# A graph attention kernel: the key/value table as two float32r parts for the one-hot fetch, and a shorter last step

**Trace summary.** One profiled execution on the slowest core, in us unless ns is written; L12 is line 12 of the kernel. 1 busy time (PEld: TensorE's weight loads), 2 busy tenths in 40 slices (PEclk: granted clock), 3 DMA queues, 4 the chain that ended last, 5 costly groups with the idle time before them and its releaser, 6 DMA issues. The chain is left out here.

```text
span 6581.3 us, 173175 instructions
## 1 busy us (share of the span) xinstructions
PE 5717.0 (87%) x44274; PEld 3493.6 (53%) x44274; DVE 5192.9 (79%) x17757; ACT 1120.9 (17%) x4722; POOL 4548.9 (69%) x4915
## 2 busy tenths in 40 slices
PE   7997888888888888888888888888888888888887
PEld 5775555555555556555555555556555545555554
DVE  6557888888888887888888888887887878788877
ACT  3222111111111112111111111112111111111111
POOL 1223777777777775777777777775777777777775
PEclk9997888888888886888888888887888888888887
DMA  4553333333333333333333333333433333333333
GB/s 127 159 158 106 98 98 99 98 98 100 98 98 98 98 98 98 100 98 100 97 98 99 98 98 98 98 98 94 105 98 99 97 98 98 98 98 98 101 97 79
DMA packets 711040, 669.46 MB, mean 102 GB/s; under 512 B 395804, under 2 KB 532958, under 8 KB 710990
## 3 DMA queue, kind: packets, MB, share of 16 engines
q0 software_dynamic: 155168, 307.34, 19.0%
q1 hardware_dynamic: 526730, 308.56, 17.4%
q10 hardware_dynamic: 29092, 52.97, 2.6%
HBM read 646.47 MB, written 21.78 MB: 102 GB/s over the span
## 5 line engine op out<-in xcount | busy, mean ns | idle before, releaser
L1818 POOL DMA_INDIRECT Gall<-KV,sdn x4647 | 4412.3, 949 | 1446.1 <-issue 1372.0
L1115 PE MATMUL pG<-KVS,oh 128*128 128x512 f32 (+1 forms) x5226 | 2956.0, 721 | 25.6 <-DVE lm L835 6.4
L1115 PEld LDWEIGHTS pG<-KVS,oh 128*128 128x128 f32 x5226 | 1195.1, 240 | 1398.5 <-issue 1383.6
L1149 ACT ACTIVATE vals<-dd 128x16 f32<-128x16 f32 (+1 forms) x606 | 131.7, 217 | 3988.9 <-DVE dd L960 3940.6
L1103 PE MATMUL pY<-O,vals 128*66 128x42 f32 (+1 forms) x10576 | 755.6, 233 | 0.0
L882 DVE TENSOR_TENSOR kj<-Gall,pE 128x512 f32<-128x512 f32 x603 | 407.7, 676 | 402.4 <-DMA Gall<-KV,sdn 377.3
L1103 PEld LDWEIGHTS pY<-O,vals 128*66 128x66 f32 (+1 forms) x10576 | 683.2, 139 | 47.0 <-ACT vals L1157 35.2
L1088 PE MATMUL pY<-fw,Ob 128*42 128x6 bf16 (+1 forms) x4800 | 211.5, 166 | 457.7 <-DVE cr L933 456.8
L1036 PE MATMUL pE<-bd,ea 64*128 64x128 f32 x4848 | 472.5, 317 | 14.8 <-PEq L1400 13.4
L870 DVE SCALAR_TENSOR_TENSOR oh<-kb,prow,pM 128x512 f32<-128x512 int16 (+1 forms) x606 | 472.3, 779 | 15.4 <-DMA kb<-K 13.7
L896 DVE TENSOR_REDUCE al<-kj 128x16 f32<-128x512 f32 (+1 forms) x603 | 414.3, 687 | 20.8
(11 more groups left out here) (243 smaller groups left out, 6654.7 us busy)
## 6 DMA issues: line engine op xcount, KB each, us to landing
db<-D SPq DMA_DIRECT2D x606, 256.0 KB, 3.7
ea<-in_ea SPq DMA_DIRECT2D x606, 128.0 KB
Gall<-KV,sdn POOLq DMA_INDIRECT x4647
db<-D ACTq DMA_DIRECT2D x202, 256.0 KB, 3.6
qw<-QT SPq DMA_DIRECT2D x1818, 5.2 KB
dr<-in_dr SPq DMA_DIRECT2D x1212, 4.0 KB
ea<-in_ea SPq DMA_DIRECT2D x202, 64.0 KB, 3.5
sdn<-in_sdn SPq DMA_DIRECT2D x606, 12.0 KB
```

Of the source, the lines that this page charges most:

```text
L1115: p = e.matmul(pG[:, 0:128 * m], oh[s.slot][:, n, :], KVS[:, 4 * q:4 * q + m, :].rearrange("p t c -> p (t c)"), start=k == 0 and n == 0, s ...
L1818: e.indirect_dma_start(G[u][:, j, :], None, kvtab, bass.IndirectOffsetOnAxis(ap=sdn[u][:, j:j + 1], axis=0)).then_inc(s_g[u], 16)
```

**Timings so far.**

| | us |
|---|---|
| time before, median of 3 runs (6577.23 to 6577.5) | 6577.28 |
| the profiled execution's own time | 6583.01 |
| its span | 6581.3 |

**Task.**

```python
def _transformer_conv(x, src, dst, eattr, Wq, bq, Wk, bk, Wv, bv, We, Ws, bs, H, C, concat):
    q = (x @ Wq + bq).reshape(n, H, C)
    k = (x @ Wk + bk).reshape(n, H, C)
    v = (x @ Wv + bv).reshape(n, H, C)
    e = (eattr @ We).reshape(-1, H, C)
    kj = k[src] + e
    alpha = jnp.sum(q[dst] * kj, axis=-1) / jnp.sqrt(jnp.float32(C))
    m = jax.ops.segment_max(alpha, dst, num_segments=n)
    a = jnp.exp(alpha - m[dst])
    s = jax.ops.segment_sum(a, dst, num_segments=n)
    a = a / (s[dst] + 1e-16)
    vj = v[src] + e
    out = jax.ops.segment_sum(a[..., None] * vj, dst, num_segments=n)
    return out.reshape(n, H * C) + x @ Ws + bs
h = jnp.maximum(_layernorm(x), 0.0)
x = x + mean_layer(h)                   # 16 edge features, relu, segment mean
h = jnp.maximum(_layernorm(x), 0.0)
h = prelu(conv0(h)); h = prelu(conv1(h)); x = x + conv2(h)   # H = 2, 2, 1
```

**Modification.** The table in SBUF gets two float32r versions: the upper part, which is the value written as float32r (`KVH`, in the place of `KVS`), and the rest (`KVL`, in the place of `hT`, the transposed node features). The one-hot matrices are float32r too, and each of the 13 products becomes two, one with each part. The parts are made chunk by chunk beside the queries ahead of each attention pass, with the one-hot buffers as intermediate store. The columns `hT` and the weights `wn` are widened from 65 to 128 rows: rows past the 65th meet zero weights, and GpSimd writes the ones in `hT` anew in the node phases after an attention pass. The last step of a pass holds 4 tiles of real edges; its fetches and vector operations are cut to these, and the drain is put in another order, with banks of their own for the last sums. VectorE begins a pass only when the node phase's ScalarE work is done.

```diff
         self.peel = (self.blocks - 4) % 3 + 1
+        self.tail = max(1, min(T, -(-(e - (self.blocks - 1) * BE) // 128)))
         self.smax = W + self.blocks + -(-(n + 1) // W) + 3 + 3
...
     KVS = sb("KVS", [128, NT, 128])
-    hT = sb("hT", [65, NCOL])
+    KVH = nc.alloc_sbuf_tensor_at("KVH", [128, NT, 128], F32R, offset=nc.sbuf_base - 512 * NT)
+    hT = sb("hT", [128, NCOL])
+    KVL = nc.alloc_sbuf_tensor_at("KVL", [128, NT, 128], F32R, offset=nc.sbuf_base - 512 * NT)
...
-    wn = sb("wn", [65, 4, 256])
+    wn = sb("wn", [128, 4, 256])
...
-    oh = [sb(f"oh{u}", [128, PIECE[2], 128]) for u in range(3)]
+    oh = [sb(f"oh{u}", [128, PIECE[2], 128], F32R) for u in range(3)]
...
-        e.activation(hT[64:65, :], ones[64:65, 0:1].to_broadcast([1, NCOL]), ACT.Copy).then_inc(su_A, 1)
+        e.activation(hT[64:128, :], ones[64:128, 0:1].to_broadcast([64, NCOL]), ACT.Copy).then_inc(su_A, 1)
...
-                oG += [("clr", c) for c in fo]
+                oG += [(o, c) for c in fo for o in (("one", "clr") if kind == "mid" else ("clr",))]
...
-            oA += [(o, c) for o in q_A]
-            oV += [(o, c) for o in q_V]
+            oA += [(o, c) for o in q_A + ["th"]] + ([("kh", c - 2)] if c >= 2 else [])
+            oV += [(o, c) for o in q_V + ["kl"]]
+        if late:
+            oA += [("kh", NG - 2), ("kh", NG - 1)]
...
+            if kind == "mid":
+                e.wait_ge(own["G"], pG_["one", c])
...
+                upper_A(e, c)
+                if c >= 2:
+                    upper_in_place_A(e, c - 2)
+            if late:
+                upper_in_place_A(e, NG - 2)
+                upper_in_place_A(e, NG - 1)
...
+        def part(c):
+            return oh[c % 3][:, 0:tiles_of[c], :]
+
+        def upper_A(e, c):
+            if c >= 3:
+                e.wait_ge(own["A"], pA["kh", c - 3])
+            e.activation(part(c), KVS[:, cells(c), :], ACT.Copy).then_inc(own["A"], 1)
+
+        def upper_in_place_A(e, c):
+            e.wait_ge(own["V"], pV["kl", c])
+            if c == 0:
+                for k in range(SL):
+                    e.wait_ge(s_kv[k], kv_landed[k])
+            e.activation(KVH[:, cells(c), :], part(c).bitcast(F32), ACT.Copy).then_inc(own["A"], 1)
...
+                if kind == "mid":
+                    if c:
+                        e.wait_ge(own["G"], pG_["clr", c - 1])
+                    e.memset(hT[64:128, 512 * c:512 * c + 128 * tiles_of[c]], 1.0).then_inc(own["G"], 1)
+                    e.wait_ge(own["G"], pG_["one", c])
...
+                lower_V(e, c)
...
+        def lower_V(e, c):
+            e.wait_ge(own["A"], pA["th", c])
+            e.wait_ge(own["P"], pP["qs", c])
+            e.tensor_tensor(KVL[:, cells(c), :], KVS[:, cells(c), :], part(c).bitcast(F32),
+                            ALU.subtract).then_inc(own["V"], 1)
...
-                p = e.matmul(pG[:, 0:128 * m], oh[s.slot][:, n, :],
-                             KVS[:, 4 * q:4 * q + m, :].rearrange("p t c -> p (t c)"),
-                             start=k == 0 and n == 0, stop=k == 2 and n == PIECE[k] - 1)
+                for h, table in enumerate((KVH, KVL)):
+                    p = e.matmul(pG[:, 0:128 * m], oh[s.slot][:, n, :],
+                                 table[:, 4 * q:4 * q + m, :].rearrange("p t c -> p (t c)"),
+                                 start=k == 0 and n == 0 and h == 0, stop=k == 2 and n == PIECE[k] - 1 and h == 1)
...
+        TAIL = z.tail
+        HT = -(-TAIL // 4)
+        TT = 4 * HT
...
+        bank = {3: pG, 2: pE[2], 1: pE[0], 0: pE[1]}
+        fac_at = {k: bank[k][0:66, 64:65] for k in (3, 2, 1)}
...
-            v_sel(e, s0, dV, 1)
+            full = first_pick // 3
+            e.wait_ge(s_g[s0.slot], s0.times(16 * (T - 1), 16 * (min(TAIL, T - 1) + full)))
+            if TAIL == T:
+                v_sel(e, s0, dV, 1)
+                e.wait_ge(dV, nV["sel0"])
+            else:
+                e.sem_inc(dV, 1)
+            e.tensor_tensor(kj[:, 0:TT, :].rearrange("p (h x j) c -> p h x j c", h=HT, x=2),
+                            G[s0.slot][:, 0:TT, 0:64].rearrange("p (h x j) c -> p h x j c", h=HT, x=2),
+                            pEtiles[s0.slot][:, 0:HT], ALU.add).then_inc(dV, 1)
+            e.tensor_tensor(vj[s0.slot][:, 0:TT, :].rearrange("p (h x j) c -> p h x j c", h=HT, x=2),
+                            G[s0.slot][:, 0:TT, 64:128].rearrange("p (h x j) c -> p h x j c", h=HT, x=2),
+                            pEtiles[s0.slot][:, 0:HT], ALU.add).then_inc(dV, 1)
+            e.wait_ge(dA, nA["tb0"])
+            flags(e, s0).then_inc(dV, 1)
             e.wait_ge(dP, nP["Fb1"])
             masked(e, s1, fw[s1.slot][:, :, 0:H]).then_inc(dV, 1)
             masked(e, s1, fm[:, :, 0:H]).then_inc(dV, 1)
             e.wait_ge(dV, nV["fm1"])
             split_flo(e, s1).then_inc(dV, 1)
             v_cr(e, s1).then_inc(dV, 1)
+            e.wait_ge(dV, nV["kj0"])
+            e.wait_ge(dP, nP["q0"])
+            e.tensor_tensor(kj[:, 0:TT, :], kj[:, 0:TT, :],
+                            pQ[:, 0:64 * TT].rearrange("p (j c) -> p j c", c=64), ALU.mult).then_inc(dV, 1)
+            e.wait_ge(dV, nV["prod0"])
+            e.tensor_reduce(al[s0.slot][:, 0:H * T].rearrange("p (h j) -> p j h", h=H)[:, 0:TT, :],
+                            kj[:, 0:TT, :].rearrange("p j (h c) -> p j h c", h=H), AX.X, ALU.add).then_inc(dV, 1)
             v_d1(e, s2).then_inc(dV, 1)
             e.wait_ge(dV, nV["d1_2"])
             minus(e).then_inc(dV, 1)
-            e.wait_ge(dA, nA["tb0"])
-            flags(e, s0).then_inc(dV, 1)
+            e.wait_ge(dP, nP["Mn1"])
+            maxima(e, s1, "1")
+            e.wait_ge(dV, nV["flag0"])
+            e.wait_ge(dP, nP["aT0"])
+            e.tensor_tensor_scan(Fs[0:H * T, :], flg[s0.slot][0:H * T, :], pAT[0:H * T, :], -BIG,
+                                 ALU.add, ALU.max).then_inc(dV, 1)
             e.wait_ge(dA, nA["w2"])
...
+        def weigh_tail(e, s):
+            u = s.slot
+            return e.tensor_tensor(
+                vals[u][:, 0:TT, 0:64].rearrange("p j (h c) -> p j h c", h=H),
+                vj[u][:, 0:TT, :].rearrange("p j (h c) -> p j h c", h=H),
+                vals[u][:, 0:TT, 64:64 + H].unsqueeze(3).to_broadcast([128, TT, H, C]), ALU.mult)
...
-        def gathers(e, s):
+        def gathers(e, s, tiles=T):
             u = s.slot
             ge16(e, s_i, 1, s)
             hold(e)
-            for j in range(T - 1 if picks(s) else T):
+            for j in range(min(tiles, T - 1) if picks(s) else tiles):
...
-            with e.Fori(AHEAD, n) as i:
+            with e.Fori(AHEAD, n - 1) as i:
                 for c in range(3 + z.peel, 6 + z.peel):
                     gathers(e, At(i, c))
+            for c in range(z.peel, 2 + z.peel):
+                gathers(e, At(n, c))
+            gathers(e, At(n, 2 + z.peel), TAIL)
...
-            att_pass[l]["V"](e, [before[l]["done"]["G"], before[l]["done"]["V"], (Mb_V, l + 1), (bfp_V, 1)])
+            att_pass[l]["V"](e, [before[l]["done"]["G"], before[l]["done"]["V"], before[l]["done"]["A"], (Mb_V, l + 1), (bfp_V, 1)])
```

More of the change, by code:

```diff
@@ L7 @@
 F32 = mybir.dt.float32
+F32R = mybir.dt.float32r
 I32 = mybir.dt.int32
@@ L231, in build @@
     pSP = place(["t0", "d0", "t1", "d1", "f0", "s0", "s1", "g0", "g1"])
-    pSG = place(["ident0", "cmat0", "e00", "ones", "ident", "cmat", "e0", "row", "iota"])
+    pSG = place(["ident0", "cmat0", "e00", "ones", "wn0", "ident", "cmat", "e0", "row", "iota"])
     idle = float(z.idle)
@@ L238, in sync_setup @@
         e.wait_ge(su_V, pSV["bd32"])
+        e.wait_ge(su_G, pSG["wn0"])
         e.dma_start(wn[0:64, 0, 128:192], a["W1"][0:64, :]).then_inc(s_w, 16)
@@ L266, in pool_setup @@
         e.memset(ones[:, :], 1.0).then_inc(su_G, 1)
+        e.memset(wn[:, :, :], 0.0).then_inc(su_G, 1)
         e.wait_ge(su_G, pSG["ones"])
@@ L1000, in v_sum @@
             return e.tensor_tensor(c, c, out[0:AR, 0:W], ALU.add)
[L1002 to L1007, removed]
         def v_acc(e, s):
@@ L1159, in edge_pass @@
         dV, dP, dA = (sem(f"{name}_drain_{k}") for k in "VPA") if att else (None, None, None)
-        nV = place(["sel0", "fhi1", "fm1", "flo1", "cr1", "d1_2", "d_2", "flag0", "vals2", "facc3", "acc3",
[4 rows of a table removed]
-        nP = place(["Fb1", "q0", "agg3", "Mn1", "Me1", "agg2", "aT0", "Fb0", "Mn0", "Me0", "agg1", "fac0", "agg0"])
+        TAIL = z.tail
+        HT = -(-TAIL // 4)
+        TT = 4 * HT
+        nV = place(["sel0", "kj0", "vj0", "flag0", "fhi1", "fm1", "flo1", "cr1", "prod0", "alpha0", "d1_2", "d_2",
[3 rows of a table added]
+        nP = place(["Fb1", "q0", "Mn1", "aT0", "agg3", "Me1", "Fb0", "Mn0", "agg2", "Me0", "agg1", "fac0", "agg0"])
         nA = place(["tb0", "lb0", "w2", "fb1", "fbw1", "Ob0", "w1", "fb0", "fbw0", "w0"])
+        bank = {3: pG, 2: pE[2], 1: pE[0], 0: pE[1]}
+        fac_at = {k: bank[k][0:66, 64:65] for k in (3, 2, 1)}
         def vector_drain(e, n):
```

(70 more changed lines are left out.)

**Predicted.** The prediction took GpSimd's back-to-back row fetches to set the attention loop's pace, leaving the joints between passes. Its terms, -15 + 12 - 4 = -7 us, less 2 for shorter products at the joints, gave 6568 us, range 6542 to 6595.

**After the run.** Run time stayed within half a per cent, down by 0.23%.

The changed kernel takes 6562.51 us (12 runs, 6561.28 to 6567.15), the kernel before 6577.39 us (12 runs, 6574.65 to 6580.8). The ratio is 0.9977 with a 95% interval of 0.9968 to 0.9985: faster by 0.23% (0.15 to 0.32%).

A forecast was written before the change was run, and what follows sets the result against it.

The forecast's parts named there:

- The loops keep their length: Attention loops: GpSimd's 23 fetches in three steps, 28.8 us, stay and set the pace, so the loops get no shorter.
- The products cost half or less: One-hot products on TensorE, 2956 us: two float32r passes take roughly half or less, hardly any of it reaching the end.
- strongest way to a slower kernel (6640 us): Attention loop: TensorE's clock falls, short products slow, 606 steps leave GpSimd's pace by 0.1 us or more each: 6640 us.
- The end of a pass, 15 us: GpSimd's 18.95 us idle before the fold: no selection, four tiles instead of eight, 5 us less each, 15 us in all.
- Shorter products at the joints, 2 us: Joints between passes: shorter products there take another 2 us off the sum.
- The making of the parts, 12 us of cost: Thirteen chunks before each pass: two more ScalarE copies and one VectorE subtraction each, 4 us longer, three times 12 us.
- The wider products, 4 us: Two middle folds: with 128 rows in the products the clock, 0.50, may be full, perhaps 4 us shorter together.

**Why the forecast held, and which of its terms were off.**

The forecast was 6568 us with a range of 6542 to 6595; measured were 6562.51 us against 6577.39 us, ratio 0.9977 (0.9968 to 0.9985). The forecast gave a gain of 9 us; it was 14.9. It had put the largest chance, 0.44, on a change within 0.2%; the measured gain of 0.23% lies just beyond, with an interval (0.15 to 0.32%) that holds both. Of the terms of its sum two came out at the forecast size by other ways than it gave, which is luck, and one was three times too small.

**The main cause.** GpSimd's fetches set the pace of the attention loops, and the change leaves them alone there; what it moved lies at the ends of the passes and in the node phases between them. Three pieces of the change were measured one at a time. With the last step of each pass put back from four to eight tiles the kernel took 6577.54 us: the short step is worth 15.0 us. With the node phase's products put back from 128 to 65 rows it took 6574.98 us: the rows are worth 12.5 us. With the float32 products back and no float32r parts made it took 6550.6 us: the parts cost 11.9 us. So the gain comes from the short last step and the 128 rows, and the table in parts takes almost half of it back. The sum, -15.0 - 12.5 + 11.9 = -15.6 us, stands beside the measured -14.9. That is closer than the runs allow: each interval is about 6 us to either side, and by the ratios (1.0003, 0.9997 and 0.996 against 0.9977) the three terms are 17, 13 and 11 us. Signs and rough sizes are shown, not the single microseconds. The new order of the drain, the ones that GpSimd writes anew and VectorE's wait for ScalarE ahead of a pass were not taken back one by one.

**The loops keep their length: right.** The forecast said that 23 fetches of 1.25 us in three steps set the pace and that cheaper products would not reach the end. GpSimd made 799 fetches in the 1000 us from 1000 to 2000 in both kernels, and past the first 24 fetches of a pass they came every 1.254 us before and every 1.253 us after. With one fetch less in every third step the changed kernel fell by 246.3 us and the kernel before by 247.4 us. So even with the pace that much faster the float32 products were not the limit.

**The products cost half or less: too much hoped for, without effect on the time.** TensorE was busy with the one-hot products for 2189 us instead of 2956, 26% less. At the same clock they did cost about half: four products took 6.4 us in float32 at a granted clock of 0.57, and 3.75 us in two float32r parts at 0.50. But float32 products at the full clock took 3.65 us, and the granted clock in the loop went from 0.85 to 0.69, so more of the products ran at 1.2 GHz. The fall of the clock that the forecast named as its strongest way to a slower kernel (6640 us) thus happened, and short products did get slower (those of the edge features, `pE<-bd,ea`, 416 ns instead of 317). It cost nothing that shows, since VectorE's waits for TensorE did not grow and it went on waiting for the fetched rows, 148.9 us in that stretch against 67.5.

**The end of a pass, 15 us: right in size, mostly by another way.** It was estimated as 5 us a pass and measured as 15.0 us for three. The forecast took all of it from the time that GpSimd idles between its last fetch and the fold, by fewer vector operations and no selection. That time hardly moved: 18.2, 18.8 and 18.3 us in the three passes instead of 19.0, 18.7 and 18.8. With the last step back at eight tiles, in the new order of the drain, it was 20.0, 19.7 and 19.5 us, so the four tiles are worth about 1.25 us of it a pass. The other 3.75 us are the three fetches of 1.25 us that the short step does not issue, which the forecast's sum does not hold. The new order of the drain, the other half of that edit, shows no gain.

**Shorter products at the joints, 2 us: not shown.** GpSimd idled ahead of the folds 18.2, 18.8 and 18.3 us with the parts and 19.5, 18.4 and 18.2 us with float32 products: less than 1 us apart in all, no more than single traces differ by.

**The making of the parts, 12 us of cost: right in size, wrong in mechanism.** The forecast let ScalarE's two copies a chunk lengthen the node phase by 4 us, and the first gated fetch, the first that waits for a buffer of its own pass, wait for that. The phase hardly grew: from the first fetch to the end of VectorE's part it took 20.8 us (2581.43 to 2602.22) instead of 19.8 (2592.61 to 2612.42). The gated fetch at 2613.72 had 0.30 us of idle time ahead of it, as any other (the 0.62 us that the forecast read as its wait before held the same 0.30 us of issue); with products of 65 rows it was 1.70 us, so the faster clock made the room. The time went into the fetches that run beside the node phase. There VectorE now works in rounds of four operations and 1.72 us, a fetch beside them takes 1.42 us instead of about 1.0, and the first 24 intervals of the three passes lose 11.8 us in the changed kernel and 2.9 us without the parts. These 8.9 us are most of the 11.9; the rest is within the interval. That VectorE does it, and not ScalarE, was shown by adding its subtraction alone to the kernel without parts: the ratio to the kernel before rose from 0.996 to 0.9981, and the same 1.42 us fetches came back. It is not enough that VectorE has no gap: without the subtraction it had hardly any either, in rounds of three operations and 1.13 us, and the fetches took 0.94 to 1.16 us. The Trainium skill, GPSIMD Engine Reference, Key points, says that GpSimd shares its interfaces to SBUF with VectorE and that the two collide on VectorE instructions in a 2-port performance mode or with two SBUF inputs. Three of the four operations of VectorE's round here have two SBUF inputs, the added subtraction among them, and the trace agrees: one fetch for each round of 1.72 us. The fourth is a CAST with one input, and a stretched fetch ends about 0.16 us after it; which of the operations holds the fetch was not tried.

**The wider products, 4 us: mis-sized, and this is why the gain was larger than forecast.** The granted clock of the node phase between the first two attention passes was 0.50, which is 1.2 GHz, with products of 65 rows, while TensorE was busy for 46.28 of 50 us. With 128 rows it was 0.92, near 2.4 GHz, at 35.45 us of busy time. Eight product instructions took 0.89 us instead of 1.70. From the fold's first clear to the next fetch the joint went from 39.2 to 34.0 us. The forecast took only "perhaps 4 us" for the two joints, with no row of both widths to size it by, where the rows were worth 12.5 us, and it left out the node phase ahead of the first attention pass, where the first fetch comes at 588.74 us in the changed kernel and at 590.96 us with 65 rows.

**What to carry to other kernels.**

Read first which engine issues back to back, and test it by taking one of its instructions away: here 198 fetches less brought their full 246 us, and a quarter off the largest item of TensorE was worth nothing. Where a joint runs at half the clock although TensorE is busy, try products over all 128 rows, with zero weights for the rest. Before VectorE work is placed beside GpSimd's fetches, look at how long each fetch takes there with it and without it: one subtraction a chunk took the fetches from about 1.0 to 1.42 us, and the table in parts lost 11.9 us, the larger part of it in this way. Busy times of two groups of instructions on TensorE must not be added up where the instructions overlap: here the sum is 3093 us and the time 2189.

**What the runs showed of the hardware.**

- An indirect fetch of 128 rows takes GpSimd 0.94 us and 0.30 us of issue, in the loop. Beside a VectorE queue without gaps it takes 0.94 to 1.16 us where VectorE's round is two TENSOR_TENSOR of SBUF operands and a CAST (1.13 us), and 1.42 us, in step with the round, where one more TENSOR_TENSOR makes it 1.72 us. 28 of the 31 stretched fetches end 0.15 to 0.19 us after the CAST.
- The granted clock followed the shape of the products: 0.50 with 65 rows at 92% and 93% busy (46.22 and 46.28 of 50 us), 0.92 with 128 rows at 71% (35.45 of 50 us), and nothing else differs between the runs of 46.22 and 35.45.
- Four one-hot products (128x512) took 3.65 us in float32 at a granted clock of 1.00 and 6.38 us at 0.57; in two float32r passes they took 3.75 us at 0.50.
- The one-hot products in two float32r passes left the loop at a granted clock of 0.69, where float32 products of the same sizes had 0.85. What of this is due to the type and what to the idle time between them was not tried.
- Two chips differed by 0.2% on the same kernel (6576.2 and 6589.05 us), as much as the change is worth; only ratios on one chip decide here.
